# Folding two layer norms into weights and evacuations in a three-stage decoder layer, with a two-bank inverse transform and new engine orders

### What does this kernel compute?

```python
x = x + attn(layernorm(x))           # qkv = x @ Wqkv.T + bqkv; 16 heads of 8; softmax; @ Wo.T + bo
x = x + xattn(layernorm(x), ctx)     # Q, K, V; corr = irfft(rfft(Q) * conj(rfft(K))) along the 64 tokens
                                     # 4 largest of corr, softmax over them, rolled V summed; @ wo
x = x + ffn(layernorm(x))            # sigmoid gate, 2 of 8 experts; square(relu(xe @ wu.T)) @ wd.T, hidden 256
layernorm(x) = (x - mean) / sqrt(var + 1e-5)   # over the 128 features, no scale or shift
```

### Which lines change?

Five parts.

1. The first norm's subtraction moves into the weights. Two new TensorE steps `cent.0.0` and `cent.0.1` multiply a constant 1/128 matrix (`mean_of`) with the qkv weights and the query weights; VectorE subtracts the result, in place. Centring a weight matrix over its input features does what centring x does. `nm1` goes; `xt` transposes x as it landed. The factor 1/sqrt(var) is applied in the evacuation of `qkv`, on tokens.
2. The second norm: the mean through the centred query weights, the factor on the constants of the forward transform. The new step `fw` (ScalarE, two activations with a per-partition scale) makes scaled constants for each tile; `dft` takes `x12` itself. `nm2` goes.
3. `corr` writes two banks: each half takes 64 rows (two batches) and 128 columns, three accumulated matmuls, the halves alternating.
4. The normalised tiles `xn` have four slots instead of eight, so that `nm3` of chunks 2 and 3 waits for `xt3` of chunks 0 and 1.
5. New orders on all engines and new banks. On TensorE `wt.0` now stands ahead of `ov.1`, `up.3`, `qp.3`, `y2.1`, `g.2`, `up.4`, `corr.3`, `ov.2`, `up.5`, `y2.2`, `xt3.1`, `up.6`, `gate.1`, `up.7`, `up.8`, `down.0`.

```diff
-        warm.12.0 xt.0.0 cdft.0.0 qkv.0.0 qkv.0.1 xt.1.0 xt.2.0 cproj.0.0 qkv.1.0 qkv.1.1 vtr.0.0 qkv.2.0 vtr.0.1 qkv.2.1
...
-        vt2.2.0 pv.3.1 wo.2.0 g.1.0 ov.1.0 xt3.0.0 vt2.3.0 y2.1.0 gate.0.0 dft.2.0 wo.3.0 up.0.0 qp.2.0 up.1.0 up.2.0 xt3.1.0
-        up.3.0 corr.2.0 wt.0.0 dft.3.0 gate.1.0 up.4.0 qp.3.0 up.5.0 up.6.0 up.7.0 corr.3.0 wt.1.0 g.2.0 down.0.0 down.1.0
...
+        warm.12.0 xt.0.0 cent.0.0 xt.1.0 cent.0.1 qkv.0.0 xt.2.0 qkv.0.1 xt.3.0 qkv.1.0 qkv.1.1 qkv.2.0 qkv.2.1 cdft.0.0 vtr.0.0
...
+        corr.1.0 pt.3.3 y2.0.0 pv.3.0 pv.3.1 dft.2.0 qp.2.0 vt2.3.0 xt3.0.0 wo.3.0 gate.0.0 corr.2.0 g.1.0 up.0.0 up.1.0 up.2.0
+        dft.3.0 wt.0.0 ov.1.0 up.3.0 qp.3.0 y2.1.0 g.2.0 up.4.0 corr.3.0 ov.2.0 up.5.0 y2.2.0 xt3.1.0 up.6.0 gate.1.0 up.7.0
+        up.8.0 down.0.0 up.9.0 down.1.0 g.3.0 down.2.0 wt.1.0 xt3.2.0 up.10.0 ov.3.0 gate.2.0 down.3.0 y2.3.0 down.4.0 down.5.0
...
     "DVE": """
-        top.2.1 pick.1.0 w8.2.0 pick.1.1 pick.1.2 w8.2.1 qp.3.0 w8.2.2 pick.1.3 w8.2.3 pick.1.4 w8.2.4 pick.1.5 w8.2.5 pick.1.6
-        pick.1.7 rel.0.0 rel.1.0 rel.2.0 rel.3.0 rel.4.0 top.3.0 top.3.1 w8.3.0 w8.3.1 w8.3.2 w8.3.3 w8.3.4 rel.5.0 w8.3.5
...
+        st1.0.0 cent.0.0 st1.1.0 cent.0.1 st1.2.0 qkv.0.0 st1.3.0 qkv.0.1 ft.0.0 ft.0.1 qkv.1.0 qkv.1.1 wtop.0.0 wtop.0.1 ft.1.0
...
+        pick.0.2 w8.2.0 pick.0.3 pick.0.4 w8.2.1 pick.0.5 w8.2.2 pick.0.6 w8.2.3 pick.0.7 w8.2.4 w8.2.5 qp.3.0 y2.1.0 st3.1.0
+        top.3.0 top.3.1 nm3.1.0 w8.3.0 w8.3.1 w8.3.2 y2.2.0 w8.3.3 st3.2.0 w8.3.4 xtop.1.0 w8.3.5 pick.1.0 pick.1.1 rel.0.0
+        rel.1.0 nm3.2.0 rel.2.0 pick.1.2 rel.3.0 pick.1.3 rel.4.0 pick.1.4 rel.5.0 pick.1.5 pick.1.6 pick.1.7 rel.6.0 rel.7.0
...
     "ACT": """
+        exp.0.2 exp.0.3 whi.0.2 whi.0.3 vtr.2.0 vtr.2.1 vt2.0.0 cproj.1.0 cdft.2.0 cdft.3.0 cproj.2.0 exp.1.0 exp.1.1 exp.1.2
+        fw.0.0 exp.1.3 dft.0.0 vtr.3.0 vtr.3.1 exp.2.0 vt2.1.0 ex.0.0 exp.2.1 exp.2.2 exp.2.3 cproj.3.0 exp.3.0 fw.1.0 exp.3.1
...
     "POOL": """
+        rs1.0.0 x12.0.0 x12.1.0 rs1.1.0 x12.2.0 rs1.2.0 vpar.0.0 vpar.0.1 rs1.3.0 x12.3.0 vpar.1.0 vpar.1.1 wlo.0.0 wlo.0.1
...
     "SP": """
-        wdma.0.0 wdma.1.0 store.0.0 wdma.2.0 wdma.3.0 store.1.0 store.2.0 store.3.0""",
+        wdma.0.0 wdma.1.0 wdma.2.0 store.0.0 wdma.3.0 store.1.0 store.2.0 store.3.0""",
...
+    if name == "corr":
+        return [(name, a, 0), (name, a, 1)]
...
+                if name == "fw":
+                    act.wait_ge(done["rs2"], a + 1)
...
+                    for t in range(2):
+                        last = nc.scalar.activation(fw[:, a % 2, t], con[:, C_FWD:C_FWD + 2 * 2 * NF], ACT.Identity,
+                                                    scale=rstd[:, CHUNKS + a, t:t + 1])
...
+                if name == "cent":
+                    dve.wait_ge(full["cent"], part + 1)
+                    w = wmid_sb[:, W_Q:W_Q + D] if part else wqkv_sb[:]
+                    nc.vector.tensor_tensor(w, w, psum(name, 0, part)[:, 0:(D if part else 3 * D)], ALU.subtract).then_inc(done[name], 1)
                 if name == "qkv":
+                    dve.wait_ge(done["rs1"], a + 1)
...
-                    nc.vector.tensor_tensor(nat[:, t, :, :, 32 - HD:32].rearrange("p c j d -> p (c j) d"), proj, bias,
-                                            ALU.add).then_inc(done["qkv"], 1)
+                    nc.vector.scalar_tensor_tensor(nat[:, t, :, :, 32 - HD:32].rearrange("p c j d -> p (c j) d"), proj,
+                                                   rstd[:, a, t:t + 1], bias, ALU.mult, ALU.add).then_inc(done["qkv"], 1)
...
                 if name == "y2":
-                    dve.wait_ge(done["nm2"], a + 1)
+                    dve.wait_ge(full["dft"], a + 1)
...
                 if name == "dft":
-                    pe.wait_ge(done["nm2"], a + 1)
+                    pe.wait_ge(done["wo"], a + 1)
+                    pe.wait_ge(fw_ready, a + 1)
...
                 if name == "corr":
-                    c_ps = bank(name, a)
+                    halves = [bank(name, a, two) for two in range(2)]
                     for i in range(3):
-                        last = mm(c_ps[:, 0:NB * L], prod[:, a % 2, i, :], con[:, C_INV + NB * L * i:C_INV + NB * L * (i + 1)],
-                                  start=(i == 0), stop=(i == 2))
+                        for two in range(2):
+                            rows = slice(2 * NF * two, 2 * NF * (two + 1))
+                            at = C_INV + NB * L * i + 2 * L * two
+                            last = mm(halves[two][:, 0:2 * L], prod[rows, a % 2, i, :], con[rows, at:at + 2 * L], start=(i == 0),
+                                      stop=(i == 2))
```

More of the change, by code:

```diff
@@ L45 @@
 C_LEN = C_IOTA + 8
-MATMULS = ("xt", "cdft", "cproj", "qkv", "score", "pt", "vtr", "pv", "vt2", "wo", "dft", "qp", "corr", "g", "ov", "y2",
+MATMULS = ("cent", "xt", "cdft", "cproj", "qkv", "score", "pt", "vtr", "pv", "vt2", "wo", "dft", "qp", "corr", "g", "ov", "y2",
            "xt3", "gate", "wt", "up", "down")
-EVACS = ("xt", "cdft", "cproj", "qkv", "pt", "vtr", "pv", "vt2", "wo", "dft", "qp", "corr", "g", "ov", "y2", "xt3", "gate",
-         "wt", "up", "sq", "fin", "rs1", "rs2", "rs3", "nm1", "nm2", "nm3")
+EVACS = ("cent", "xt", "cdft", "cproj", "qkv", "pt", "vtr", "pv", "vt2", "wo", "dft", "qp", "corr", "g", "ov", "y2", "xt3", "gate",
+         "wt", "up", "sq", "fin", "rs1", "rs2", "rs3", "nm3")
@@ L63 @@
[L63 to L66, removed]
-    "DVE": """
[L68 to L75, removed]
-        top.2.1 pick.1.0 w8.2.0 pick.1.1 pick.1.2 w8.2.1 qp.3.0 w8.2.2 pick.1.3 w8.2.3 pick.1.4 w8.2.4 pick.1.5 w8.2.5 pick.1.6
-        pick.1.7 rel.0.0 rel.1.0 rel.2.0 rel.3.0 rel.4.0 top.3.0 top.3.1 w8.3.0 w8.3.1 w8.3.2 w8.3.3 w8.3.4 rel.5.0 w8.3.5
[L78 to L82, removed]
```

131 lines of the change are left out of this document (80 added, 51 removed).

### What did one profiled run look like?

The page is one execution under the profiler, slowest core; times in us unless marked ns, Lnnn a source line. Parts: engine busy times, 40 slices in busy tenths (PEclk is TensorE's granted clock), DMA queues, the critical chain, the costliest instruction groups (busy, mean ns, idle before and its releaser), DMA issues.

```text
span 141.2 us, 4101 instructions
## 1 busy us (share of the span) xinstructions
PE 123.0 (87%) x1612; PEld 104.9 (74%) x1612; DVE 104.1 (74%) x341; ACT 54.9 (39%) x117; POOL 38.5 (27%) x71
## 2 busy tenths in 40 slices
...
DMA packets 5027, 9.50 MB, mean 67 GB/s; under 512 B 368, under 2 KB 3856, under 8 KB 4240
## 3 DMA queue, kind: packets, MB, share of 16 engines
...
HBM read 8.68 MB, written 0.56 MB: 65 GB/s over the span
## 4 chain that ended last, share of the span: by engine, by line
PE 51%; DVE 25%; issue 5%; DMA 4%; ACT 1%; POOL 1%; DVEq 0%
PE ps L845 21%; PE ps L834 14%; DVE negm L497 5%; DVE feat L492 4%; PE ps L785 4%; DVE low L503 3%; DMA wb_sb<-w_dram 3%; PE ps L821 2%; DVE nat L481 2%; DVE wtop L602 2%; PE ps L800 1%; DVE onat L511 1%; PE ps L792 1%; DVE topi L555 1%; PE ps L731 1%
## 5 line engine op out<-in xcount | busy, mean ns | idle before, releaser
L641 DVE SCALAR_TENSOR_TENSOR rel<-ps,wb_sb 128x512 f32<-128x512 f32 x32 | 21.8, 690 | 13.1 <-PE ps L834 7.2
L845 PE MATMUL ps<-wdn_sb,hid 128*128 128x128 f32 x256 | 30.6, 276 | 0.0
L430 ACT ACTIVATE hid<-rel 128x512 f32<-128x512 f32 x32 | 20.2, 631 | 25.1 <-DVE rel L641 16.9
L845 PEld LDWEIGHTS ps<-wdn_sb,hid 128*128 128x128 f32 x256 | 29.5, 192 | 0.3 <-issue 0.2
L834 PE MATMUL ps<-xhi,whi 128*128 128x256 f32 x64 | 19.2, 300 | 0.1
L834 PE MATMUL ps<-xhi,wlo 128*128 128x256 f32 x64 | 17.8, 278 | 0.0
L834 PE MATMUL ps<-xlo,whi 128*128 128x256 f32 x64 | 17.8, 278 | 0.0
L372 ACT ACTIVATE prob<-ps 128x512 f32<-128x512 f32 x16 | 9.1, 599 | 9.4 <-PE ps L731 9.4
L343 POOL TENSOR_TENSOR mix<-w,con 128x128 f32<-128x128 f32 x16 | 6.1, 412 | 23.3 <-DVE w L585 23.3
L834 PEld LDWEIGHTS ps<-xhi,whi 128*128 128x128 f32 x64 | 12.1, 189 | 0.5 <-issue 0.4
L834 PEld LDWEIGHTS ps<-xlo,whi 128*128 128x128 f32 x64 | 12.1, 189 | 0.0
...
## 6 DMA issues: line engine op xcount, KB each, us to landing
wb_sb<-w_dram SPq DMA_DIRECT2D x4, 1024.0 KB, 4.7
wup_sb<-w_up SPq DMA_DIRECT2D x1, 1024.0 KB, 6.0
wdn_sb<-w_down SPq DMA_DIRECT2D x1, 1024.0 KB, 8.0
...
```

The costliest lines, as they stand in the source:

```text
L430: nc.scalar.activation(hid[:, a % 3, :], rel[:, a % 2, :], ACT.Square).then_inc(done["sq"], 1)
L641: nc.vector.scalar_tensor_tensor(rel[:, a % 2, :].rearrange("p (c t) -> p c t", c=2), psum("up", a).rearrange("p (c t) -> p c t", c=2), 0. ...
L845: last = mm(acc_ps[:, D * t:D * (t + 1)], hid[:, a % 3, 2 * P * half + P * t:2 * P * half + P * (t + 1)], wdn_sb[:, e, half, :], start=(e ...
```

### How fast was the old version?

| | us |
|---|---|
| median of 3 runs | 143.54 |
| the three runs | 144.1, 143.54, 143.08 |
| profiled execution, its own time | 142.93 |
| its span, first to last instruction | 141.2 |
| mean granted TensorE clock | 0.976 of full |

### What happened to the run time?

Faster: a run takes 4.0% less time than it did.

The changed kernel takes 137.97 us (median of four runs, 137.07 to 138.89) against 143.74 for the kernel before in the same session: ratio 0.960, 95% interval 0.953 to 0.968. A second series of six runs, made beside the last experiments, gave 138.17 us (137.27 to 138.67), ratio 0.962 (0.958 to 0.966). The forecast was 139.2 us, its range 136.8 to 141.9.

A forecast was written before the change was run, and what follows sets the result against it. Bound: VectorE's time to reach rel.0, plus the TensorE work left. TensorE ends at 83.4 + 50.3 + 0.75 = 134.5 us; span 137.2, profiled run 138.9, median placed at 139.2, range 136.8 to 141.9.

The forecast's parts named there:

- Front: Up to wtop.0.0: 2.3 us won, of which VectorE keeps 1.2, because w_up lands only at 16.4.
- Middle: VectorE's list from wtop.0.0 to pick.0.7: net 1.3 us shorter, waits about as before, so pick.0.7 starts at 72.7.
- fw: ScalarE's scaled constants ahead of dft: 0.3 us per operation, 2.3 in all, costing nothing or up to 2 us.
- rival D: ScalarE's table: Identity in another set than Exp, 10.3 us of loads, 139.2 + 6 = 145; chance 0.04.
- corr: TensorE's corr in halves run side by side: 0.65 us instead of 1.31, worth less on the path.
- pick.0.7 to rel.0: VectorE's list there 8.2 us plus 1.9 idle at qp.3, so rel.0 starts at 82.8.
- The hole: TensorE's idle gap before up.8: 1.5 us instead of 2.7, ended by rel.0 at 83.4, full clock after it.
- TensorE's list at the end: TensorE work left at 83.4, up.8 through all down: 50.3 us, plus 0.75 of waits.
- The clock term: After the hole TensorE keeps full clock, where corr.3 took 2.59 us for 1.31 at half clock before.
- A: No wait at qp.3: rel.0 near 80.9, 1.9 us earlier, time 137.3; chance 0.15.
- B: The hole before up.8 stays long and the clock falls: 139.2 + 1 + 1.5 = 141.7; chance 0.16.
- C: New waits in the attention stretch, 2.35 us, and 0.65 for corr.3 without overlap: 142.2; chance 0.09.

The follow-up runs named there:

- after_again: The changed kernel run once more, unchanged, beside the last experiments: 138.17 us (137.27 to 138.67), ratio 0.962.
- e1: The changed kernel with corr as before, three matmuls of 128 rows by 256 columns in one bank: 139.39 us, ratio 0.964.
- e4: The changed kernel with only TensorE's order changed, qp.3 right after wt.0: 138.06 us, ratio 0.958.
- e3: The changed kernel's orders, banks and corr halves, but both norms kept as in the kernel before: 143.82 us, ratio 0.994.
- e7: The changed kernel with the first norm not folded, nm1 and the earlier front orders back: 141.82 us, ratio 0.990.
- e9: The changed kernel with VectorE's wtop.0.0 and wtop.0.1 behind ft.1.1 and ScalarE's whi behind vtr.1.1: 137.67 us, ratio 0.957.
- e11: The changed kernel with 4 large and 160 small matmuls in warm, 152 more than the changed kernel's: 139.94 us, ratio 0.973.
- e8: The kernel before with eleven matmuls on zeros ahead of up.7, filling TensorE's idle time before corr.3: 143.37 us, ratio 1.000.

### Why was the prediction right, and where it was not?

The prediction of 139.2 was for the mechanism "less VectorE work until `rel.0`, no clock fall, then a fixed list of TensorE". That is what the profile shows; the median is 1.2 us below. The profiled execution is 1.8 us below what the sum gave for it (137.07 against 138.9): it is the fastest of its four runs and 0.9 under their median, where I had set only 0.3 between the two. So the median came out closer than the sum did.

- **Front.** Right. First evacuation of `qkv` 10.53 (said 10.3), VectorE idle ahead of `wtop.0.0` by 0.65 (said 1.1), its start 16.44 (said 16.4). What was not seen: this gain is capped again at `pv.0`. In after_again's profile `wtop.0.0` started at 15.56, and VectorE took up `pv.0` at 29.32, against 29.27 here. Of the 0.9 us, 0.5 went in `wtop` itself, which ran beside `vpar` there (1.29 us for the two instead of 0.76), and the rest in the wait at `pv.0`, 0.67 us instead of 0.27, for TensorE's pause.
- **Middle.** This is the mis-sized term. "Net -1.3" was 57.55 - 53.67 = 3.88 measured, so `pick.0.7` came at 70.11 and not at 72.7. Of the 2.6 us, 1.7 is idle: I had taken the waits of the new list to be "about what the list before has", 2.4, and they are 0.7. The other 0.9 is busy time: 55.17 to 52.95, 2.2 instead of 1.3. Two things make it up, by the times from each operation's start to the next one's. `wtop.0.0` and `wtop.0.1` took 0.6 us less, with no `vpar` beside them, which the prediction did not have at all; it is luck of w_up's landing, for in after_again w_up was there earlier and the 0.6 was gone. And the short `w8.2` steps, priced at 0.85, lengthened the list by only 0.2, since `w8` and its neighbours in alternation start every 0.11 us (the rows at 69.68 to 70.11), while I had paid each step its full length. The other steps give 0.3 back.
- **fw.** 394 ns each instead of 0.3 us, 3.2 in all (the prediction's 2.3 should have been 2.4 by its own price); 0.2 us of ScalarE's idle before it and no wait of VectorE's behind it. Costed at nothing, rightly. One table load in the whole execution, so rival D fell. The Trainium skill's "ScalarE: Activation LUTs", section "Table sets: the hidden batching unit", has identity in every table set, and the trace agrees.
- **corr.** 0.94 us on the path instead of 1.31, where I took 0.65 from `score`'s 16 ns a pass. That row was not like for like: `score`'s tiles split the columns too (32 x 64 in its rows), those of `corr` only the rows (64 x 128). Half of the saving is there, and e1 shows it at three of four places. The Trainium skill's drain at a change of tiling mode ("TensorEngine Tiling (Array Packing)", "Key Properties") would account for such a rest, and I had put it at hardly over 0.1; that the missing 0.29 is this drain was not tested.
- **pick.0.7 to rel.0.** 10.73 us where the sum has 8.2 + 1.9 = 10.1. The wait at `qp.3` was 2.12 (said 1.9), and `top.3` and `pick.1.0` added 0.31 and 0.32, for `corr.3` and for the gate's exponential, which I had left out. e4 shows that taking away the wait at `qp.3` by itself does not shorten this stretch.
- **The hole.** 2.0 us in four pieces instead of 1.5 in one, no clock fall. The releaser of `up.8` was named wrongly: not `rel.0` with its bank, but GpSimd's `xsp.1`, which stands behind `rs3.2` (80.11) in its queue and needs 0.71 us from 81.17. `rs3.2` in turn waits for VectorE's `st3.2`, which ends at 79.58 behind `y2.2`. So an earlier `rel.0` alone would not have brought `up.8` forward; an earlier `st3.2` could have, by up to the 0.4 us that `xsp.1` ends behind `rel.0`. Since `up.8` starts 1.13 us after `rel.0`, not 0.6, another 0.5 us went back here.
- **TensorE's list at the end.** 50.3 predicted and 0.75 of waits; measured 50.55 with the waits in it. It is 50.55 to 50.7 in every trace with the new orders, e1, e3 to e7, e9 to e11 and after_again: their ends differ as their `up.8` does. The terms from `up.8` on can be summed from the old trace, and everything that moved the end in these experiments happened before it.
- **The clock term.** The difference of lists has 1.3 us for `corr.3` and 0.5 for `wt.1` at half clock. The sum is right for the changed kernel, but the clock's share of it is not shown as a gain by itself: e8, which keeps the full clock in the kernel before, wins 0.89 us behind `rel.0` in its profile and nothing that its times can tell. The prediction didn't say that VectorE's chain through `top.3` and `w8.3` stands close behind TensorE's in that place.
- **Rivals.** A ended close to the measured time, but not by its mechanism: `qp.3` did wait. B and C did not come about: no half-clock stretch, and less waiting in attention than before.

The sum of the misses: -2.6 (middle), +0.6 (to `rel.0`), +0.5 (`up.8` behind it), -0.5 (waits of the last list): -2.0, which is 134.5 to 132.5. So the other misses, +0.6 together, covered a part of the middle's; that much of the closeness is luck.

As for the spread of 137.1 to 138.9 among runs, the mean granted clock doesn't sort it: after_again's fastest run, 137.27, had a half-clock stretch from 28.8 to 32.2, and a run with the full clock took 138.3.
